# The down-A product as two 64-column tiles, placed amid the down matmuls

### Which function is being tuned?

```python
def _lora_linear(x, W, A, B, adapter_indices):
    base = jnp.einsum('bsd,df->bsf', x, W)
    Ai = A[adapter_indices]
    Bi = B[adapter_indices]
    lora = jnp.einsum('bsr,brf->bsf', jnp.einsum('bsd,bdr->bsr', x, Ai), Bi)
    return base + lora
gate = _lora_linear(x, Wg, Ag, Bg, adapter_indices)
up = _lora_linear(x, Wu, Au, Bu, adapter_indices)
h = jax.nn.silu(gate) * up
return _lora_linear(h, Wd, Ad, Bd, adapter_indices)
```

```python
x = x + _L0_cond_ref(x, itok_B_1_198, L0_cond_weights)
x = x + _L1_cond_ref(x, itok_B_0_7, L1_cond_weights, fside_8xS_0)
x = x + _L2_cond_ref(x, L2_cond_Wg, L2_cond_Wu, L2_cond_Wd, L2_cond_Ag, L2_cond_Bg, L2_cond_Au, L2_cond_Bu, L2_cond_Ad, L2_cond_Bd, itok_B_0_7)
x = x + _L3_cond_ref(x, L3_cond_W, L3_cond_A, L3_cond_Bm, L3_cond_scalings, itok_B_0_6)
```

### Which lines change?

The product of h with the down-A rows used 128 stationary columns, in which the high half of A stood two more times, and took the high and the low half of h one after the other into the same rows of `za_ps`. Now the stationary tile has 64 columns, and the high half of h goes to partitions 0 to 63 of `za_ps`, the low half to 64 to 127. ScalarE copies the lower part out, VectorE adds it to the upper, masks the sum, and the halves are made from that. The product stands after the first four m of down c = 0, and the first `down_lora` stands after three m of c = 1. Outside the last block, down writes into `gate_ps[0]` and `up_ps[0]`, and gate and up of column group m use the other bank of their pair than before. On ScalarE the conversion of the next block's B rows (`b_hi`) stands ahead of the work on z. VectorE picks the gate and up A rows of the next block ahead of z. VectorE's two low halves of the gate and up z each wait for their own high half.

```diff
@@ -145,7 +145,7 @@
 
         x0 = sb("x0", [P, GRP, T])
         agu_blk = sb("agu_blk", [P, KT, 4, SLOTS, RANK], f16)
-        add_blk = sb("add_blk", [P, MF, 4, SLOTS, RANK], f16)
+        add_blk = sb("add_blk", [P, MF, 2, SLOTS, RANK], f16)
         bgu_got = sb("bgu_got", [P, 2, FF])
         bd_got = sb("bd_got", [P, T])
         bgu_blk = sb("bgu_blk", [P, 2, FF], f16)
@@ -168,7 +168,9 @@
         table_warm = sb("table_warm", [P, 1])
         hf = sb("hf", [P, 2, BLK])
         hs = sb("hs", [P, 2, MF, BLK], f16)
-        zdf = sb("zdf", [P, BLK])
+        zdf = sb("zdf", [2 * Q, BLK])
+        zd_low = sb("zd_low", [2 * Q, BLK])
+        zd_sum = sb("zd_sum", [2 * Q, BLK])
         zds = sb("zds", [P, BLK], f16)
         x3f = sb("x3f", [P, KT, BLK])
         x3s = sb("x3s", [P, 2, KT, BLK], f16)
@@ -179,6 +181,7 @@
         gate_ps, up_ps = bank[0:2], bank[2:4]
         za_ps, zb_ps = bank[4], bank[5]
         pair_ps = bank[6:8]
+        down_ps = gate_ps[0], up_ps[0]
 
 
         s_small, s_y = sem("small_loaded"), sem("y_stored")
...
@@ -481,18 +485,20 @@
                 def dense(m):
                     if first:
                         pe.wait_ge(s_uplo, 4)
-                    for ps, u, free in ((gate_ps[m % 2], 0, silu_done), (up_ps[m % 2], 1, hf_done)):
+                    for ps, u, free in ((gate_ps[(m + 1) % 2], 0, silu_done), (up_ps[(m + 1) % 2], 1, hf_done)):
                         if not first or m >= 2:
                             pe.wait_ge(free, 8 * j + m - 1)
+                        if m == 1 and not first:
+                            pe.wait_ge(x3f_done, 2 * j - 1 + u)
                         for k in range(KT):
                             three(ps[:], every_eighth(wgu[:, 0, u, k], m), every_eighth(wgu[:, 1, u, k], m),
                                   x2s[:, 0, k], x2s[:, 1, k], k == 0, False)
 
                 def lora(m):
-                    nc.tensor.matmul(gate_ps[m % 2][:], every_eighth(bgu_blk[:, 0], m), zg[:], start=False, stop=True
-                                     ).then_inc(pe_gate, 1)
-                    nc.tensor.matmul(up_ps[m % 2][:], every_eighth(bgu_blk[:, 1], m), zu[:], start=False, stop=True
-                                     ).then_inc(pe_up, 1)
+                    nc.tensor.matmul(gate_ps[(m + 1) % 2][:], every_eighth(bgu_blk[:, 0], m), zg[:],
+                                     start=False, stop=True).then_inc(pe_gate, 1)
+                    nc.tensor.matmul(up_ps[(m + 1) % 2][:], every_eighth(bgu_blk[:, 1], m), zu[:],
+                                     start=False, stop=True).then_inc(pe_up, 1)
 
                 for m in range(MF):
                     if m != 1:
@@ -531,27 +537,41 @@
                     mix1(j + 1)
                 if first:
                     pe.wait_ge(s_lo_pool, 1)
-                pe.wait_ge(s_dblk, 4 * (j + 1))
-                for m in range(MF):
-                    pe.wait_ge(hlo_done, 8 * j + m + 1)
-                    for h in range(2):
-                        last = nc.tensor.matmul(za_ps[:], add_blk[:, m].rearrange("p q s r -> p (q s r)"),
-                                                hs[:, h, m], start=m + h == 0, stop=m + h == MF)
-                last.then_inc(pe_zd, 1)
+                down = pair_ps if last_block else down_ps
+
+                def down_dense(c, ms):
+                    cut = slice(c * P, (c + 1) * P)
+                    for m in ms:
+                        pe.wait_ge(hlo_done, 8 * j + m + 1)
+                        three(down[c][:], wdd[:, 0, m, cut], wdd[:, 1, m, cut], hs[:, 0, m], hs[:, 1, m],
+                              m == 0, False)
+
+                def down_lora(c):
+                    nc.tensor.matmul(down[c][:], bd_blk[:, c * P:(c + 1) * P], zds[:], start=False, stop=True
+                                     ).then_inc(pe_d, 1)
+
                 if last_block:
                     pe.wait_ge(y_done, 2 * j)
                 else:
-                    pe.wait_ge(x2f_done, 2 * (j + 2))
-                for c in range(KT):
-                    cut = slice(c * P, (c + 1) * P)
-                    for m in range(MF):
-                        three(pair_ps[c][:], wdd[:, 0, m, cut], wdd[:, 1, m, cut], hs[:, 0, m], hs[:, 1, m],
-                              m == 0, False)
-                    if c == 0:
-                        pe.wait_ge(zdlo_done, j + 1)
-                        pe.wait_ge(s_bdlo, j + 1)
-                    nc.tensor.matmul(pair_ps[c][:], bd_blk[:, cut], zds[:], start=False, stop=True
-                                     ).then_inc(pe_d, 1)
+                    pe.wait_ge(silu_done, 8 * j + MF)
+                down_dense(0, range(4))
+                pe.wait_ge(s_dblk, 2 * (j + 1))
+                pe.wait_ge(hlo_done, 8 * j + MF)
+                for m in range(MF):
+                    for h in range(2):
+                        last = nc.tensor.matmul(za_ps[h * 2 * Q:(h + 1) * 2 * Q],
+                                                add_blk[:, m].rearrange("p q s r -> p (q s r)"),
+                                                hs[:, h, m], start=m == 0, stop=m == MF - 1)
+                last.then_inc(pe_zd, 1)
+                down_dense(0, range(4, MF))
+                pe.wait_ge(hf_done, 8 * j + MF)
+                down_dense(1, range(3))
+                pe.wait_ge(zdhi_done, 2 * (j + 1))
+                pe.wait_ge(zdlo_done, j + 1)
+                pe.wait_ge(s_bdlo, j + 1)
+                down_lora(0)
+                down_dense(1, range(3, MF))
+                down_lora(1)
 
 
             pe.wait_ge(s_zero, 1)
@@ -660,7 +680,7 @@
                 half(zu[Q:2 * Q], zf[2 * Q:3 * Q]).then_inc(zhi_done, 1)
                 for m in range(MF):
                     act.wait_ge(pe_gate, 8 * j + m + 1)
-                    nc.scalar.activation(silu[:, m % 2], gate_ps[m % 2][:], ACT.Silu, scale=INV
+                    nc.scalar.activation(silu[:, m % 2], gate_ps[(m + 1) % 2][:], ACT.Silu, scale=INV
                                          ).then_inc(silu_done, 1)
                     if m:
                         h_hi(j, m - 1)
@@ -682,10 +702,13 @@
                 h_hi(j, MF - 1)
                 if not last_block:
                     x2_hi(j + 1)
-                act.wait_ge(zdf_done, j + 1)
-                half(zds[:], zdf[:]).then_inc(zdhi_done, 1)
                 if not last_block:
                     b_hi(j + 1)
+                act.wait_ge(pe_zd, j + 1)
+                half(zd_low[:], za_ps[2 * Q:4 * Q]).then_inc(zdlow_done, 1)
+                act.wait_ge(zdf_done, j + 1)
+                half(zds[0:2 * Q], zdf[:]).then_inc(zdhi_done, 1)
+                half(zds[3 * Q:4 * Q], zdf[0:Q]).then_inc(zdhi_done, 1)
                 for c in range(KT):
                     act.wait_ge(x3f_done, 2 * j + c + 1)
                     half(x3s[:, 0, c], x3f[:, c]).then_inc(x3hi_done, 1)
@@ -724,7 +747,8 @@
 
             def by_batch(ap, b):
 
-                return ap[:, bass.ds(b * BPB, BPB)].unsqueeze(2).to_broadcast([P, BPB, C])
+                part = ap[:, bass.ds(b * BPB, BPB)]
+                return part.unsqueeze(2).to_broadcast([part.shape[0], BPB, C])
 
             def tokens(ap):
                 return ap.rearrange("p (b c) -> p b c", c=C)
@@ -836,9 +860,7 @@
                                               src.rearrange("p n k u h r -> p (n k u h) r")).then_inc(done, 1)
                     else:
                         src = src.rearrange("p n m h r -> p (n m) h r")
-                        nc.vector.tensor_copy(blk[:, :, 0:2, s, :], src).then_inc(done, 1)
-                        nc.vector.tensor_copy(blk[:, :, 2:4, s, :], src[:, :, 0:1, :].to_broadcast([P, MF, 2, RANK])
-                                              ).then_inc(done, 1)
+                        nc.vector.tensor_copy(blk[:, :, :, s, :], src).then_inc(done, 1)
 
             def h_lo(j, m):
                 dve.wait_ge(hhi_done, 8 * j + m + 1)
@@ -851,15 +873,16 @@
                                         ).then_inc(zf_done, 1)
                 if first:
                     b_lo(0)
-                dve.wait_ge(zhi_done, 4 * (j + 1))
+                dve.wait_ge(zhi_done, 4 * j + 1)
                 lo(zg[2 * Q:3 * Q], zf[0:Q], zg[0:Q]).then_inc(zlo_done, 1)
+                dve.wait_ge(zhi_done, 4 * j + 2)
                 lo(zu[0:Q], zf[2 * Q:3 * Q], zu[2 * Q:3 * Q]).then_inc(zlo_done, 1)
                 for m in range(MF):
                     dve.wait_ge(silu_done, 8 * j + m + 1)
                     dve.wait_ge(pe_up, 8 * j + m + 1)
                     if not first or m >= 2:
                         dve.wait_ge(hlo_done, 8 * j + m - 1)
-                    nc.vector.scalar_tensor_tensor(hf[:, m % 2], up_ps[m % 2][:], INV, silu[:, m % 2],
+                    nc.vector.scalar_tensor_tensor(hf[:, m % 2], up_ps[(m + 1) % 2][:], INV, silu[:, m % 2],
                                                    ALU.mult, ALU.mult).then_inc(hf_done, 1)
```

(19 more changed lines are left out.)

### What did one profiled run look like?

The page is one execution under the profiler, slowest core; times in us unless marked ns, Lnnn a source line. Parts: engine busy times, 40 slices in busy tenths (PEclk is TensorE's granted clock), DMA queues, the critical chain, the costliest instruction groups (busy, mean ns, idle before and its releaser), DMA issues.

```text
span 440.8 us, 6298 instructions
## 1 busy us (share of the span) xinstructions
PE 395.0 (90%) x2122; PEld 239.8 (54%) x2122; DVE 300.6 (68%) x643; ACT 175.3 (40%) x295; POOL 158.9 (36%) x175
## 2 busy tenths in 40 slices
PE   0047699799999999999999999999999999999993
PEld 0014366346774576556754676457655675467542
DVE  6777979975688386847696569837784769652521
ACT  0081444335444345435433534434553543352411
POOL 3384944470017600653035501570065204300402
PEclk9996989999999999999999999999999999999998
DMA  7850100220004100411022100410040102100101
GB/s 182 253 156 5 49 2 1 68 71 25 0 2 150 34 24 0 127 32 49 0 81 75 52 0 0 155 42 12 0 139 21 48 0 103 54 0 0 49 0 48
DMA packets 17299, 23.22 MB, mean 53 GB/s; under 512 B 10056, under 2 KB 12360, under 8 KB 17160
## 3 DMA queue, kind: packets, MB, share of 16 engines
q0 software_dynamic: 6688, 18.10, 12.9%
q1 hardware_dynamic: 1816, 3.54, 2.2%
q10 hardware_dynamic: 8784, 1.44, 1.9%
HBM read 18.88 MB, written 4.19 MB: 52 GB/s over the span
## 4 chain that ended last, share of the span: by engine, by line
PE 82%; DVE 8%; ACTq 5%; issue 3%; ACT 1%; POOL 1%; DVEq 0%
PE bank L394 23%; PE bank L396 22%; PE bank L395 22%; PE bank L538 5%; PE bank L492 3%; PE bank L494 3%; ACTq L593 3%; DVE diag L722 1%; PE bank L477 1%; DVE diag L736 1%; PE bank L553 1%; POOL out_x L338 1%; DVE hf L862 1%; ACTq L589 1%; DVE hs L722 1%
## 5 line engine op out<-in xcount | busy, mean ns | idle before, releaser
L394 PE MATMUL bank<-x2s,wgu 128*128 128x512 f16 x256 | 97.6, 381 | 3.5 <-DVE wgu L723 1.7
L395 PE MATMUL bank<-x2s,wgu 128*128 128x512 f16 x256 | 97.0, 379 | 0.0
L396 PE MATMUL bank<-x2s,wgu 128*128 128x512 f16 x256 | 97.0, 379 | 0.0
L663 ACT ACTIVATE silu<-bank 128x512 f32<-128x512 f32 x64 | 38.1, 596 | 110.0 <-PE bank L492 109.6
L862 DVE SCALAR_TENSOR_TENSOR hf<-bank,silu 128x512 f32<-128x512 f32 x64 | 44.1, 689 | 44.1 <-ACT silu L663 33.3
L366 POOL COPY rows_b_blk<-rows_b 128x1 uint32 (+1 forms) x7 | 3.8, 547 | 145.8 <-issue 145.8
L338 POOL DMA_INDIRECT out_x<-y,rows_out x31 | 34.9, 1127 | 58.4 <-ACT y L585 44.9
L394 PEld LDWEIGHTS bank<-x2s,wgu 128*128 128x128 f16 x256 | 36.7, 144 | 24.8 <-ACT silu L663 3.4
L394 PE MATMUL bank<-hs,wdd 128*128 128x512 f16 x128 | 48.6, 380 | 0.6 <-DVE x2f L782 0.6
L395 PE MATMUL bank<-hs,wdd 128*128 128x512 f16 x128 | 48.5, 379 | 0.0
L396 PE MATMUL bank<-hs,wdd 128*128 128x512 f16 x128 | 48.5, 379 | 0.0
(11 more groups left out here) (200 smaller groups left out, 702.9 us busy)
## 6 DMA issues: line engine op xcount, KB each, us to landing
wgu_raw<-in_L_cond_Wg SPq DMA_DIRECT2D x2, 512.0 KB, 7.0
wgu_raw<-in_L_cond_Wu SPq DMA_DIRECT2D x2, 512.0 KB, 11.2
wd_raw<-in_L_cond_Wd SPq DMA_DIRECT2D x1, 1024.0 KB, 13.1
ad_raw<-in_L_cond_Ad ACTq DMA_DIRECT2D x1, 512.0 KB, 17.7
out_x<-y,rows_out POOLq DMA_INDIRECT x31, 2.5
got<-in_L_cond_weights,rows_blk POOLq DMA_INDIRECT x28
x<-in_x,rows_blk POOLq DMA_INDIRECT x28, 2.7
y<-in_L_cond_W ACTq DMA_DIRECT2D x1, 256.0 KB, 5.1
```

The source lines that it names most:

```text
L394: nc.tensor.matmul(ps, whi, vhi, start=start, stop=False)
L395: nc.tensor.matmul(ps, wlo, vhi, start=False, stop=False)
L396: return nc.tensor.matmul(ps, whi, vlo, start=False, stop=stop)
L663: nc.scalar.activation(silu[:, m % 2], gate_ps[m % 2][:], ACT.Silu, scale=INV).then_inc(silu_done, 1)
```

### How fast was the old version?

| | before |
|---|---|
| median of 3 runs | 442.51 us (440.49 to 443.8) |
| the profiled execution's own time | 442.59 us |
| its span | 440.8 us |
| PE busy | 395.0 us (90%) |
| DVE busy | 300.6 us (68%) |
| ACT busy | 175.3 us (40%) |
| POOL busy | 158.9 us (36%) |
| mean granted TensorE clock | 0.984 |
| PE's share of the chain that ended last | 82% |

### What did the forecast say?

The prediction took TensorE to set the pace, waiting for z at the end of the middle blocks: 442.5 us, plus about 10 us over six middle blocks, minus 1.6 us in the last, gives 451 us, range 444 to 459.

### Faster or slower?

Slower: a run takes 5.0% more time than it did.

The changed kernel takes 464.99 us (median; 462.63 to 466.71) against 442.78 us (440.49 to 443.80) before: the ratio is 1.0505, with a 95% interval of 1.0443 to 1.0568. It is 22 us slower. In the profiled executions the span grew by 20.0 us, from 440.8 to 460.8 us.

A forecast was written before the change was run, and what follows sets the result against it.

The forecast's parts named there:

- The pairs of 64-column tiles save about 1.75 us a block if they overlap: Product of h with down-A rows, 29.3 us over eight blocks: side-by-side pairs cost about half, 1.75 us less a block.
- ScalarE's new order, the B rows ahead of z, makes TensorE stand 3.4 us at the first down_lora: Block end: B rows convert until 282.66, zds is ready at 286.1, TensorE arrives at 282.7 and stands 3.4 us.
- The matmuls behind the standstill run at the old pace, each middle block ends 1.5 us later, and the sum is 451 us: Behind the standstill, 17 matmuls take 3.65 us; blocks end about 1.5 us later, six middle blocks lose about 10 us.
- the drop of the granted clock: TensorE's standstill could also lower the granted clock, which stretches the range upwards; no separate size given.
- the landing of the B rows: ScalarE can convert the next block's B rows only from 280.66, when they have landed, for 2.00 us.
- The first block stays, the last gains 1.6 us: First block unchanged, by estimate; the last has no B rows to convert and gains 1.6 us.
- The other side, 428.5 us if z were in time: B rows there 3.4 us earlier, no stall left, eight blocks save 1.75 us each: 428.5 us; over 1% faster 0.09.

### Why the prediction came out too low

The main cause of the slower kernel is that ScalarE waits for the B rows of the next block, and converts them, ahead of its work on z of the down map. With the B rows put back behind z, and all else of the change kept, the kernel took 429.44 us instead of 464.99 us. The whole loss, and more, hangs on that one move. Of the 35.6 us between the two, 10 to 11 us are matmuls at half clock behind TensorE's standstills, and the rest is the standstills themselves.

- *The pairs of 64-column tiles save about 1.75 us a block if they overlap.* Right: the sixteen matmuls took 1.92 us instead of 3.62 us, and with z in time a middle block (one of the six between the first and the last) was 1.63 us shorter than before. The Trainium skill, in "TensorE: Matmul & The Clock Gate", Part 3 on packing small matmuls, says that matmuls addressed to different tiles of the array run concurrently, the column tile being set by the partition where the output starts in PSUM, and gives 2.38 times for three column tiles of 32. This trace agrees that they overlap, with 3.62 / 1.92 = 1.9 times for two tiles of 64.
- *ScalarE's new order, the B rows ahead of z, makes TensorE stand 3.4 us at the first down_lora, the matmul that reads z.* Right in mechanism and size for the middle blocks: seven waits, 24.0 us in sum, 3.4 us on average, one of them in the first block. The order alone, in the kernel before, gave waits of up to 1.5 us and 452.73 us. The same page of the Trainium skill, "TensorE: Matmul & The Clock Gate", Part 1, says that ScalarE takes its queue strictly in order; the trace of the changed kernel agrees, as in one block `zd_low`, ScalarE's first piece of work on z, had its input ready at 340.5 us and started at 344.87 us, behind the B rows.
- *The matmuls behind the standstill run at the old pace, each middle block ends 1.5 us later, and the sum is 451 us.* This step failed. The forecast named the drop of the granted clock, but put it into the upper end of the range and at nothing in the sum, and the 8 us up to that end (459 us) were too few for it. It happened behind all seven standstills: behind one of them, the granted clock had a mean of 0.57 over four microseconds and the down matmuls started every 0.43 us instead of 0.216 us, and a middle block was 3.53 us longer than before. With 14 extra matmuls that fill each standstill the clock stayed up and the kernel took 453.77 us, so the clock is worth 11.2 us (10.1 us by the profiled spans) of the 14 us that the forecast was short by.
- The other 3 us are two smaller terms. Without the clock's part a middle block is 49.50 - 47.55 = 1.95 us longer, so the six lose 11.7 us and not about 10. Most of the difference is the landing of the B rows: the forecast took it from one block of the kernel before, where their conversion began 8.35 us after GpSimd's copy of the row numbers, and it began 8.3 to 8.9 us, 8.6 on average, after it in the six middle blocks of the changed kernel. The other term is the first block.
- *The first block stays, the last gains 1.6 us.* The first half was wrong, the second nearly right: the last was 1.4 us shorter. The first block also has a next block, and so had a standstill of its own, 3.5 us, with the clock drop behind it. From its first gate and up matmuls to those of the second block it took 53.3 us before, 55.5 us in the changed kernel, 54.7 us with the standstill filled, and 51.9 us with the B rows put back behind z.
- *The other side, 428.5 us if z were in time.* The condition did not hold in the changed kernel, as the B rows landed no earlier, but its price was right: with z put in time in another way, the B rows converted behind it, the kernel took 429.44 us.

What the low halves of z that wait singly, and the swapped gate and up banks, are worth was not measured alone. The kernel with the B rows put back has them too, and its middle blocks show no wait of TensorE for z and are 1.63 us shorter than before, so they are no part of the loss.

### What carries over to other kernels?

When an engine off the critical path has two jobs for the end of a stage, put first the one that the bottleneck engine waits for, above all when the other one must wait for a DMA first. A wait that is moved forward on an in-order engine delays all that stands behind it, and a chain that grew by two steps makes the move dearer. Where TensorE would stand for some microseconds, count the matmuls behind the standstill at the lower clock as well, in the sum and not only in the range: here a standstill of 3.4 us cost about 1.6 us more behind it, and one of 1.5 us or less cost nothing more.

### What did the runs show of the hardware?

In the changed kernel each of the seven standstills, 3.4 us on average, was followed by matmuls at the 1.2 GHz level (behind one of them, a granted clock of 0.57 over 348 to 352 us). In the kernel before with the order alone, one of 1.2 us left the granted clock at 1.00, and behind none of its seven, the longest 1.5 us, did the matmuls get slower. The matmuls that filled the standstills, whose result nobody reads, made the changed kernel 11.2 us faster. Two tiles of 64 columns with different moving data, in one bank at partitions 0 and 64, overlap almost fully: 1.92 us for sixteen, so that a pair starts every (1.92 - 0.38) / 7 = 0.22 us, 0.38 us being the length of one. The dense matmuls behind them keep their 0.216 us.
